# Side work of the second layer dealt anew over a batch's sixteen steps

**Profiler page.** One profiled execution on the slowest core, in us unless ns is written; L12 is line 12 of the kernel. 1 busy time (PEld: TensorE's weight loads), 2 busy tenths in 40 slices (PEclk: granted clock), 3 DMA queues, 4 the chain that ended last, 5 costly groups with the idle time before them and its releaser, 6 DMA issues.

```text
span 1502.3 us, 37766 instructions
## 1 busy us (share of the span) xinstructions
PE 1330.9 (89%) x11005; PEld 837.6 (56%) x11006; DVE 964.9 (64%) x2381; ACT 927.6 (62%) x2269; POOL 519.0 (35%) x532
## 2 busy tenths in 40 slices
PE   4888888958989999999999999677989899898987
PEld 3665566624656666666666666344555555565553
DVE  5888888664545566555655633244787786877764
ACT  4877777724656666666666666334766667566653
POOL 1045444565324433431000001665554554442000
PEclk9999999979999999999999999988999999999999
DMA  2044444469788766766676545766655645543000
GB/s 73 29 176 183 156 148 148 178 231 315 270 288 288 262 224 237 264 215 231 229 236 219 184 146 152 131 105 89 103 83 80 107 67 89 96 69 70 2 15 29
DMA packets 96149, 233.42 MB, mean 155 GB/s; under 512 B 11824, under 2 KB 11824, under 8 KB 91440
## 3 DMA queue, kind: packets, MB, share of 16 engines
q0 software_dynamic: 33712, 113.79, 30.4%
q1 hardware_dynamic: 62336, 118.34, 23.6%
HBM read 140.84 MB, written 91.24 MB: 154 GB/s over the span
## 4 chain that ended last, share of the span: by engine, by line
PE 44%; DMA 10%; DVE 8%; issue 7%; ACT 3%; POOL 3%; SPq 2%; DVEq 0%; POOLq 0%; ACTq 0%
PE bank L1329 18%; PE bank L1353 10%; PE bank L1586 6%; DMA xs<-y_tiles,slot_ix 6%; PE bank L1317 4%; POOL xs L449 2%; PE bank L277 2%; DMA xg<-x_slots 2%; PE bank L1340 1%; PE bank L297 1%; PE bank L1592 1%; DVE l_nmax L344 1%; DMA x_slots<-blank 1%; ACT l_probs L312 1%; PE bank L259 1%
## 5 line engine op out<-in xcount | busy, mean ns | idle before, releaser
L1329 PE MATMUL bank<-wh,xT 128*128 x1280 | 340.3, 328 | 6.2 <-DVE hp L1445 4.1
L449 POOL DMA_INDIRECT xs<-y_tiles,slot_ix x120 | 192.3, 1603 | 238.2 <-DMA y_tiles<-ysb 98.9
L312 ACT ACTIVATE l_probs<-bank,l_bias 128x256 f32<-128x256 f32 (+1 forms) x512 | 225.1, 451 | 59.5 <-DVE l_bias L346 58.8
L1329 PE MATMUL bank<-wl,xT 128*128 x640 | 209.7, 328 | 0.0
L344 DVE TENSOR_REDUCE l_nmax<-bank 128x2 f32<-128x512 f32 (+1 forms) x256 | 158.4, 619 | 66.6 <-PE bank L259 38.8
L1435 DVE SCALAR_TENSOR_TENSOR hv<-bank,sg 128x192 f32<-128x192 f32 x160 | 57.0, 356 | 222.9 <-ACT sg L1389 200.6
L1404 ACT ACTIVATE ysb<-bank,xg 128x512 f32<-128x512 f32 x160 | 109.9, 687 | 118.3 <-PE bank L1353 118.3
L324 ACT ACTIVATE l_probsT<-bank 128x512 f32<-128x512 f32 (+1 forms) x256 | 140.8, 550 | 67.1 <-PE bank L297 66.7
L1383 ACT ACTIVATE xT<-bank 128x1024 f16<-128x1024 f16 x160 | 162.6, 1017 | 14.2 <-PE bank L1317 13.8
L1329 PEld LDWEIGHTS bank<-wh,xT 128*128 128x128 f16 x1280 | 125.6, 98 | 81.3 <-issue 11.1
L1353 PE MATMUL bank<-wh,hT 128*128 x480 | 156.3, 380 | 0.9 <-issue 0.6
(11 more groups left out here) (249 smaller groups left out, 2580.9 us busy)
## 6 DMA issues: line engine op xcount, KB each, us to landing
xg<-x_slots SPq DMA_DIRECT2D x160, 272.0 KB, 2.8
y_tiles<-ysb SPq DMA_DIRECT2D x160, 256.0 KB, 2.5
raw<-in_experts_dram POOLq DMA_DIRECT2D x30, 1280.0 KB, 7.2
x_slots<-blank SPq DMA_DIRECT2D x33, 272.0 KB, 5.2
xs<-in_x_dram SPq DMA_DIRECT2D x8, 512.0 KB, 4.7
cbuf<-in_ctx_dram SPq DMA_DIRECT2D x8, 512.0 KB, 5.7
stage<-in_mats_dram POOLq DMA_DIRECT2D x4, 1024.0 KB, 7.7
room<-in_ctx_dram SPq DMA_DIRECT2D x8, 512.0 KB, 5.1
```

What stands on the lines that cost most here:

```text
L312: last = self.nc.scalar.activation(self.probs[:, s % 2, u, 0:nk], self.pS[s % 2][:, u * S : u * S + nk], ACT.Exp, bias=self.bias[:, s % 4, ...
L449: return nc.gpsimd.indirect_dma_start(to, None, self.y_tiles[0 : (MT + 1 - k) * P, :], ix, compute_op=ALU.add)
L1329: last = nc.tensor.matmul(bGU[t.place % 2][:, 0:GU], xT[:, t.place % 2, xo + c * P : xo + (c + 1) * P], wp[:, bass.ds(w, 1), c * GU : (c + ...
```

**Old kernel.**

| | us |
|---|---|
| median of 3 runs (1507.03 to 1513.49) | 1507.68 |
| the profiled execution, its own time | 1504.07 |
| its span | 1502.3 |
| TensorE busy | 1330.9 (89%) |
| VectorE busy | 964.9 (64%) |
| ScalarE busy | 927.6 (62%) |
| GpSimd busy | 519.0 (35%) |

**Computes.**

```python
def attention(q, k, v, kv_mask=None):
    s = jnp.einsum('bqhd,bkhd->bhqk', q, k) * SCALE
    ...
    p = jax.nn.softmax(s, axis=-1)
    return jnp.einsum('bhqk,bkhd->bqhd', p, v)
...
q = rms_norm(x @ w_q.T + b_q, g_q).reshape(b, -1, HEADS, HEAD_DIM)
k_img = rms_norm(ctx_img @ w_k_img.T + b_k_img, g_k_img).reshape(...)
v_img = (ctx_img @ w_v_img.T + b_v_img).reshape(...)
img_x = attention(q, k_img, v_img)          # 16 heads of 32, 256 keys
...
# the model
x = x + tanh(g_xattn[0]) * causal_attention(layernorm(x), ctx, ctx)
x = x + tanh(g_ffn[0]) * mixture_of_experts(layernorm(x))     # 32 experts, top 8
x = x + tanh(g_xattn[1]) * (attention as above of layernorm(x) and ctx, then @ w_o.T + b_o)
x = x + tanh(g_ffn[1]) * (layernorm(x) @ ternary(weight).T + bias)
```

**Modification.** Six pieces move to other steps, one gets a "<"; TensorE's wait for the two last copied stacks of q and k is split, the 6th before the next batch's first scores and the 8th before the scores of step 8; ScalarE waits for stacks turned (6 of 8) before it writes the context halves, and for all 8 before the x halves. VectorE's table may now have pieces with "<", which none has.

```diff
 PREP1 = dict(
-    pe={..., 5: ["P2"], 6: ["T2"], 7: ["T3", "P3"], ...},
+    pe={..., 5: ["P2"], 7: ["T2", "T3", "P3"], ...},
-    dve={..., 12: ["k3", "S4", "S5"], 13: ["S6", "S7"]})
+    dve={..., 12: ["k3"], 13: ["S4", "S5", "S6", "S7"]},
 POST1 = dict(
-    pe={..., 13: ["<g0", "g1"], 14: ["<h0"], 15: ["h1"]},
-    act={1: ["b0"], 4: ["b1", "c0"], 5: ["c1"], 11: ["f0"], 13: ["f1", "g0", "g1"]},
-    pool={10: ["d1"]},
+    pe={..., 13: ["<g0", "g1"], 14: ["<h0"], 15: ["<h1"]},
+    act={1: ["b0"], 4: ["b1", "c0"], 5: ["c1"], 11: ["f0", "f1"], 13: ["g0", "g1"]},
+    pool={12: ["d1"]},
...
         if s + 2 < STEPS:
+            if s + 2 == STEPS // 2:
+                pe.wait_ge(*self.copied(b.n, 7))
             self.pe_scores(b, s + 2)
         elif more:
             if s + 2 == STEPS:
-                self.wait_stack(pe, b.next().n)
+                pe.wait_ge(*self.copied(b.next().n, 5))
             self.pe_scores(b.next(), s + 2 - STEPS)
...
             if piece == "sx":
                 act.wait_ge(xn_ready, b.n + 1)
+                act.wait_ge(at.stack_ps, 8 * b.n + 8)
...
             elif piece == "sc":
-                act.wait_ge(at.stack_ps, 8 * b.n + 8)
+                act.wait_ge(at.stack_ps, 8 * b.n + 6)
```

More of the change, by code:

```diff
@@ L157 @@
 PREP1 = dict(
-    pe={1: ["T0"], 2: ["<T1", "P0"], 4: ["P1"], 5: ["P2"], 6: ["T2"], 7: ["T3", "P3"], 8: ["<S0", "<S1"],
+    pe={1: ["T0"], 2: ["<T1", "P0"], 4: ["P1"], 5: ["P2"], 7: ["T2", "T3", "P3"], 8: ["<S0", "<S1"],
         9: ["<P4", "<S2"], 10: ["S3", "P5"], 12: ["S4", "S5"], 13: ["S6", "S7"], 15: ["v"]},
     act={0: ["sc"], 1: ["T0"], 2: ["T1"], 4: ["sx"], 5: ["P0"], 6: ["P1", "T2"], 7: ["k0", "T3"], 8: ["k1", "P3"],
-         9: ["P4"], 10: ["k2"], 11: ["k3"]},
+        9: ["P4"], 10: ["k2"], 11: ["k3"]},
     pool={5: ["xc"], 7: ["P1"], 11: ["P4"]},
     dve={0: ["sc"], 2: ["P0"], 4: ["xc", "P1", "xn"], 6: ["sx", "P2"], 7: ["k0", "P3"], 8: ["k1", "S0", "S1"],
-         9: ["P4", "S2"], 10: ["S3", "r", "k2"], 11: ["P5"], 12: ["k3", "S4", "S5"], 13: ["S6", "S7"]})
+        9: ["P4", "S2"], 10: ["S3", "r", "k2"], 11: ["P5"], 12: ["k3"], 13: ["S4", "S5", "S6", "S7"]},
+)
 POST1 = dict(
-    pe={0: ["a0"], 1: ["a1"], 5: ["<c0", "c1"], 6: ["d0"], 8: ["d1"], 13: ["<g0", "g1"], 14: ["<h0"], 15: ["h1"]},
-    act={1: ["b0"], 4: ["b1", "c0"], 5: ["c1"], 11: ["f0"], 13: ["f1", "g0", "g1"]},
-    pool={10: ["d1"]},
+    pe={0: ["a0"], 1: ["a1"], 5: ["<c0", "c1"], 6: ["d0"], 8: ["d1"], 13: ["<g0", "g1"], 14: ["<h0"], 15: ["<h1"]},
+    act={1: ["b0"], 4: ["b1", "c0"], 5: ["c1"], 11: ["f0", "f1"], 13: ["g0", "g1"]},
+    pool={12: ["d1"]},
     dve={0: ["a0"], 1: ["a1"], 3: ["b0"], 5: ["b1"], 7: ["d0"], 9: ["d1"], 11: ["e"], 12: ["f0"], 13: ["f1"],
-         14: ["h0"], 15: ["h1"]})
+        14: ["h0"], 15: ["h1"]},
+)
 POST_LAST1 = dict(
@@ L1941, in body @@
                     at.dve_step(dve, b, s, more, before=do_post)
+                    ahead = [piece for piece in PREP["dve"].get(s, []) if piece.startswith("<")] if do_prep else []
+                    for piece in ahead:
+                        dve_prep_(dve, b.next(), piece.lstrip("<"), prep)
                     for piece in pieces(post_of(b)["dve"], s) if do_post else []:
@@ L1945, in body @@
                         dve_post_(dve, b, piece, post)
-                    for piece in pieces(PREP["dve"], s) if do_prep else []:
+                    for piece in PREP["dve"].get(s, [])[len(ahead) :] if do_prep else []:
                         dve_prep_(dve, b.next(), piece, prep)
```

**After the run.** The kernel now needs 1.1% less time.

| | before | after |
|---|---|---|
| median of 4 runs, us | 1507.36 | 1487.51 |
| lowest to highest, us | 1502.12 to 1513.49 | 1486.82 to 1493.59 |
| span of the profiled execution, us | 1502.3 | 1491.8 |
| TensorE busy, us | 1330.9 | 1331.9 |
| granted clock over the span | 0.978 | 0.976 |

The ratio is 0.9885 with a 95% interval of 0.9854 to 0.9916: by it the kernel is 17.3 us faster (12.7 to 22.0). The two medians differ by 19.9 us, which lies within that interval.

The account below looks back on a forecast made before the run. The prediction took TensorE to set the second layer's pace, so side work pays only by closing its gaps. It summed 1.5 us a batch to 10 us over six to seven batches, giving 1498 us, range 1491 to 1506.

Parts of the forecast that it names:

- The step that failed: GpSimd, second layer: the power placed behind the indirect transfer at step 12 finishes just in time for VectorE; no gain stated.
- Steps 13 and 14: Second layer: TensorE's waits of 1.39 and 0.88 us go, one of some 0.9 us comes; net 1.2 us a batch.
- The last ternary product (h1) ahead: Second layer, batch's start: VectorE is through about 0.6 us sooner, where TensorE waits 0.66 us for it.
- T2: Second layer, moved from step 6 to 7: a 0.58 us wait goes, ScalarE runs late; 0 to 0.5 us lost a batch.
- The sum: Second layer: all parts together gain 1.5 us a batch, 10 us over six to seven batches.
- The first layer: The kernel's first layer: the change gains nothing there.
- The clock: Second layer, after step 13: a clock that dips less would add little; no size given.

**Why the prediction was wrong.**

The prediction was 1498 us (1491 to 1506), and the kernel took 1487.5 us. The direction was right, the gain too small: 10 us forecast, 17.3 us by the ratio. The change moves five pieces of side work (T2, S4, S5, f1 and d1) to other steps, puts one (h1) ahead of a product, and splits a wait.

The main cause of the measured outcome is that TensorE, which sets the pace of the second layer, waits less in each of six batches: 15.9 us less in all between the first and the seventh batch's reciprocal (367.3 us before, 351.4 after). Two things make up most of it, about equal in size. One is the parts at steps 13 and 14: ScalarE's split of the second normalized tile at step 11, stacks 4 and 5 copied at step 13, and TensorE waiting for six copied stacks instead of eight (6.7 us over six batches, measured alone). The other is GpSimd's power for the finished batch (d1), moved from step 10 to 12, where it no longer holds back an indirect transfer (5.4 to 6.2 us over five batches). The second the prediction had at nothing.

- **The step that failed** is "the power on GpSimd behind the indirect transfer at step 12 finishes just in time for VectorE". It asked only whether the power's own reader would wait at its new place (it doesn't). It didn't ask what had stood behind the power at the old place. There, GpSimd waited 5.6 us for VectorE's variance, a transfer that could have gone some 6 us sooner stood behind it, and its 1.6 us then fell ahead of the scale of the next batch's q, which began 1.3 us behind its squares instead of 0.2. From there VectorE (0.98 us), ScalarE (1.97 us) and then TensorE, for the exponentials of steps 12 and 13 (0.28 and 0.91 us), waited in turn. With the power back at step 10 in the changed kernel a batch took 59.4 us instead of 58.3; with that move alone in the kernel before, 59.85 instead of 61.1. That is 5.4 to 6.2 us in the five batches that have transfers, by the batches of single profiled executions; timed alone in ten runs, the move gave 2.7 us, with an interval from a loss of 1.4 to a gain of 6.9. In the sixth, which has none, neither run showed a difference.
- **Steps 13 and 14** were counted at 1.2 us a batch: two waits of 1.39 and 0.88 us gone, one of 0.9 us for a copied stack come (these three alone make 1.4; the 1.2 is not worked out). These parts alone measured 1.15 us a batch and 6.5 us of the time (ratio 0.9957, 0.9936 to 0.9977), and the new wait was 0.83 us. The step was right. Inside it the finer wait is the larger part: with the wait for all stacks put back a batch took 0.87 us more, with ScalarE's second split back at step 13 only 0.3 us more, since at step 11 the split adds 0.5 us to the wait for the exponentials.
- **The last ternary product (h1) ahead** of the product of probabilities and values was counted at 0.6 us a batch. The wait of 0.66 us is gone in the traces of all five kernels that have the move, and by subtraction in the sixth batch it is worth 0.69 us. The move was not undone by itself. The step was right.
- **T2**, the turn of an input tile, at step 7 instead of 6 was counted at 0 to 0.5 us lost. With T2 back at step 6 a batch took 0.13 us less. The step was right.
- **The sum** of 1.5 us a batch is what the sixth batch gained, to 0.05 us (59.83 to 58.29): it is the one of the six without transfers on GpSimd, so there the forecast's parts were the whole account. In the other five the parts add up to 1.15 + 1.25 + 0.66 - 0.13 = 2.9 us, and 2.8 us were measured. Five times 1.25 us is 6.2 us, most of the 7 us by which the forecast fell short.
- **The first layer** was to gain nothing. Over its first 300 us TensorE was busy 247.25 us before and 247.37 after, and its waits for copied stacks are 1.4 and 1.2 us: right.
- **The clock** was to add little. In one batch of the profiled execution of before it fell at step 14, right behind the waits of step 13 (0.57 over the 4 us from 1240, where TensorE had been busy 2.47 of the 4 us before; mean 0.97 in that batch, 62.4 us instead of 61.1). The other batches have the same waits and a clock of 1.00, so the waits alone don't decide it. After, it was 1.00 in all six middle batches but lower in the last stretch, 2.3 us longer there. So in this pair of executions it took 1.3 us from before and up to 2.3 us from after. How much of the 17.3 us beyond the 15.5 us that batches at full clock account for (five times 2.8 and 1.5) is the clock, or chance, stays open.

**What to carry to other kernels.**

When an instruction moves in an in-order queue, cost both ends of the move: whether it is in time at its new place, and what was blocked behind it at the old one. An engine that is idle 5 us and then has three things to do at once is the sign of it, even at a busy share of 35%. A wait that two engines feed is worth less than its length when the cure puts work on the other engine (here the split at step 11 saves 0.83 us at the wait for a stack and adds 0.52 us at the wait for the exponentials, 0.3 us in all), while a wait for data that isn't needed yet can be worth all of it (0.87 of 0.88 us).

**What was not expected of the hardware.**

GpSimd's power for the finished batch, on 128x2 elements, is shown at 0.71 us where it waited for VectorE (at step 10), and at 1.48 us in the kernel after, where it begins within the 1.77 us of the indirect transfer ahead of it (1226.73 and 1227.95). It is so in the second to the fifth batch of all five kernels with the power at step 12 and transfers ahead of it (1.47 to 1.49 us), and 0.69 us in their sixth, which has no transfer. Spans on GpSimd are rough, so this may be a matter of where one ends and the next begins; it was not tried apart. Also, the gains of single parts (1.15, 1.08 to 1.25, 0.66 and -0.13 us) add up to the 2.8 us of the whole within 0.15 us a batch, although the parts sit on four engines.
